# Attention weights and context laid out turned by the host, their turning on TensorE taken out

### What is the reference?

```python
# B, TQ, TK, D, H = 2, 1024, 2048, 512, 16
def attention(x_q, ctx, mask):
    Q, K, V = x_q @ Wq.T + bq, ctx @ Wk.T + bk, ctx @ Wv.T + bv      # 16 heads of 32
    scores = where(mask, -inf, Q @ K.T / sqrt(32))
    return (softmax(scores) @ V) @ Wo.T + bo
x = x + attention(layernorm(x), ctx_1024, mask)
h = layernorm(x)
return x + routed_top2(h) + shared(h)     # silu(h @ w1) * (h @ w3) @ w2 for each expert
```

### Which lines change?

The host lays each attention weight out as (128, 4, 512), with the contraction index on partitions, and each tile of 128 context rows as its transpose. The load writes the weights straight into `wt` and the context into `ctx_sb`, which the projections read. The turnings on TensorE and the copies on ScalarE are gone. Wo is loaded after the first context load and awaited at the output projection. SyncE waits for the V projection, where it waited for the context's turning, before it loads expert weights into the buffer that holds the context.

```diff
-ENTRY = """next x_turn, next kv_turn 0, old o_turn, next kv_turn 1, next q_proj, next q_rest, old o_proj, next mask_rest,
+ENTRY = """next x_turn, old o_turn, next q_proj, next q_rest, old o_proj, next mask_rest,
            old h_norm, next kv 0, old h_turn, old router, next kv 1, old rank,
...
             def load_weights(i):
-                sp.dma_start(w_nat[:, i], (wq, wk, wv, wo)[i].rearrange("(c p) d -> p c d", p=P)).then_inc(weights_in[i], 16)
+                sp.dma_start(wt[:, i], (wq, wk, wv, wo)[i]).then_inc(weights_in[i], 16)
...
-            for i in range(2, 4):
-                load_weights(i)
+            load_weights(2)
...
                             sp.dma_start(dst, src).then_inc(ctx_in, 16)
+                        with sp.If(b == 0):
+                            load_weights(3)
                         mask_load(width, b * TB, first)
                         x_load(b * TB + 1, (b * TB + 1) * P)
 
-                        wait_apart(sp, ctx_ps, BASE + 2 * (b + 1), sp_waited)
+                        wait_apart(sp, v_ps, BASE + 2 * (b + 1), sp_waited)
                         load_experts(*shared, b * (SHARED // B), SHARED // B, shared_in)
                         load_experts(*routed, b * (EARLY // B), EARLY // B, early_in)
...
-            pool.wait_ge(wt_ps, 4 * DC)
             pool.wait_ge(small_in, 16 * 6)
...
-            for i in range(4 * DC):
-                w, c = divmod(i, DC)
-                if i % DC == 0:
-                    if w == 1:
-
-                        pe.wait_ge(scan_ok, B)
-                        nc.tensor.matmul(o_ps[0:1, 0:B * KTILES], ones_col[:], hidden.rearrange("p b k -> p (b k)"),
-                                         start=True, stop=True).then_inc(hidden_n, 1)
-                    pe.wait_ge(weights_in[w], 16)
-                if i >= 2:
-
-                    pe.wait_ge(wt_ok, i - 1)
-                for oc in range(DC):
-                    ins = nc.tensor.transpose(bank[i % 2][:, oc * P:(oc + 1) * P], w_nat[:, w, oc, c * P:(c + 1) * P], ident[:])
-                ins.then_inc(wt_ps, 1)
-
-            def kv_turn(n, to_ps, src, counts):
-                turn(to_ps, src).then_inc(ctx_ps, counts)
+            pe.wait_ge(scan_ok, B)
+            nc.tensor.matmul(o_ps[0:1, 0:B * KTILES], ones_col[:], hidden.rearrange("p b k -> p (b k)"),
+                             start=True, stop=True).then_inc(hidden_n, 1)
...
-                pe.wait_ge(ctx_ok, m + counts)
...
-                        kv_project(b * 2 + n * width.kv, bank[0], bank[1], ctx_t[n], width.kv)
+                        kv_project(b * 2 + n * width.kv, bank[0], bank[1], ctx_sb[n], width.kv)
...
                     if step == "o_proj":
+                        pe.wait_ge(weights_in[3], 16)
                         pe.wait_ge(ot_ok, t + 1)
...
-            pe.wait_ge(wt_ok, 4 * DC)
+            for i in range(3):
+                pe.wait_ge(weights_in[i], 16)
             attend(pe, kv_stage, tile)
...
-            for i in range(4 * DC):
-                act.wait_ge(wt_ps, i + 1)
-                nc.scalar.copy(wt[:, i // DC, i % DC, :], bank[i % 2]).then_inc(wt_ok, 1)
...
+        if name.startswith("L0_xattn_W"):
+            a = _np.ascontiguousarray(a.reshape(D, DC, P).transpose(2, 1, 0))
+        if name == "ctx_1024":
+            a = _np.ascontiguousarray(a.reshape(B, KTILES, P, DC, P).transpose(0, 1, 4, 3, 2).reshape(B, TK, D))
```

More of the change, by code:

```diff
@@ L140, in entry_order @@
 def entry_order(width):
-    left_out = [f"next kv_turn {width.ktiles}", f"next kv {width.ktiles}", f"next scores {width.ahead}"]
+    left_out = [f"next kv {width.ktiles}", f"next scores {width.ahead}"]
     return ",".join(entry for entry in ENTRY.split(",") if " ".join(entry.split()) not in left_out)
@@ L259, in build @@
         mask_all = [big[:, b * TB * TK // 4:(b + 1) * TB * TK // 4].bitcast(U32) for b in range(B)]
-        w_nat = acc[:, 0:4 * D * DC].rearrange("p (w c d) -> p w c d", w=4, c=DC)
         def carve(tensor):
@@ L286, in build @@
         ctx_sb = [shared_w[:, WEXP + i * D:WEXP + (i + 1) * D] for i in range(2)]
-        ctx_t = p_sb
         zeros = probs[:, 0:D]
@@ L344, in build @@
         scan_step, scan_ok, hidden_n, win_ok = sem("scan_step"), sem("scan_ok"), sem("hidden_n"), sem("win_ok")
-        wt_ps, wt_ok = sem("wt_ps"), sem("wt_ok")
-        ctx_ps, ctx_ok, k_ps, v_ps, k_ok, v_ok = (sem(n) for n in ("ctx_ps", "ctx_ok", "k_ps", "v_ps", "k_ok", "v_ok"))
+        k_ps, v_ps, k_ok, v_ok = (sem(n) for n in ("k_ps", "v_ps", "k_ok", "v_ok"))
         ln1_step, ln1_var, ln1_std, xn_ok = sem("ln1_step"), sem("ln1_var"), sem("ln1_std"), sem("xn_ok")
@@ L501, in _ @@
             with sp.Else():
+                load_weights(3)
                 with sp.Fori(0, B) as b:
                     with sp.Fori(0, KTILES) as n:
-                        sp.wait_ge(ctx_ps, BASE + b * KTILES + n)
+                        sp.wait_ge(v_ps, BASE + b * KTILES + n)
                         sp.dma_start(ctx_sb[0], ctx_rows[ds(b * TK + n * P, P), :]).then_inc(ctx_in, 16)
@@ L684, in _ @@
         def _(pe):
-            for s in (attended, ctx_ps, x_turned, r_turned, r_down):
+            for s in (attended, v_ps, x_turned, r_turned, r_down):
                 pe.sem_inc(s, BASE)
@@ L734, in kv_stage @@
                     pe.wait_ge(ctx_in, 16 * (b * KTILES + n + 1))
-                    kv_turn(0, p_ps[0], ctx_sb[0], 1)
-                    kv_project(b * KTILES + n, m_ps[:], p_ps[1][:], ctx_t[0], 1)
+                    kv_project(b * KTILES + n, m_ps[:], p_ps[1][:], ctx_sb[0], 1)
                 pe.wait_ge(k_ok, BASE + (b + 1) * KTILES)
@@ L744, in tile @@
                     r_to = bank[3] if first else r_bank[width]
-                    if step == "kv_turn":
+                    if step == "kv":
                         if n == 0:
                             pe.wait_ge(ctx_in, 16 * 2 * (b + 1))
-                        kv_turn(n, p_ps[n], ctx_sb[n], width.kv)
-                    if step == "kv":
-                        kv_project(b * 2 + n * width.kv, bank[0], bank[1], ctx_t[n], width.kv)
+                        kv_project(b * 2 + n * width.kv, bank[0], bank[1], ctx_sb[n], width.kv)
                     if step == "x_turn":
@@ L992, in _ @@
                            g_t[:].unsqueeze(1).to_broadcast([P, 2 * KPAD // D, D])).then_inc(pad_ok, 1)
-            for i in range(4 * DC):
-                act.wait_ge(wt_ps, i + 1)
-                nc.scalar.copy(wt[:, i // DC, i % DC, :], bank[i % 2]).then_inc(wt_ok, 1)
-            def ctx_copy(m, n, counts):
-                act.wait_ge(ctx_ps, BASE + m + counts)
-                nc.scalar.copy(ctx_t[n][:], p_ps[n][:]).then_inc(ctx_ok, counts)
             def kv_stage(b):
-                with act.Fori(0, KTILES) as n:
-                    ctx_copy(b * KTILES + n, 0, 1)
+                pass
             def tile(width, order, tiles, first=False, b=None):
                 for step, n, when, t in steps(order, tiles):
-                    if step == "kv_turn":
-                        ctx_copy(b * 2 + n * width.kv, n, width.kv)
                     if step == "x_turn":
@@ L1191, in kv_add @@
                     keys_narrow(n, m, counts).then_inc(k_ok, counts)
-                dve.wait_ge(v_ps, m + counts)
+                dve.wait_ge(v_ps, BASE + m + counts)
                 nc.vector.tensor_tensor(vals[width][:, ds(n * D, D)], v_bank, bv_row[:], ALU.add).then_inc(v_ok, counts)
```

### Where does the old version spend its time?

One profiled execution on the slowest core, in us unless ns is written; L12 is line 12 of the kernel. 1 busy time (PEld: TensorE's weight loads), 2 busy tenths in 40 slices (PEclk: granted clock), 3 DMA queues, 4 the chain that ended last, 5 costly groups with the idle time before them and its releaser, 6 DMA issues.

```text
span 855.4 us, 15537 instructions
## 1 busy us (share of the span) xinstructions
PE 752.2 (88%) x4270; PEld 607.6 (71%) x4271; DVE 512.1 (60%) x1611; ACT 254.7 (30%) x777; POOL 275.9 (32%) x275
## 2 busy tenths in 40 slices
PE   0779999996779999999997549999999998999996
PEld 0657777874658887888875427777777776888885
DVE  5165777675466566666662584444444447777775
ACT  3424444453114445444452002222222232000000
POOL 5114343331312231323311492960800005232230
PEclk9799999998889999999996679999999999999998
DMA  9540011110500001101200722753533223232232
GB/s 317 173 141 26 27 50 38 43 57 29 189 26 15 15 26 37 38 14 69 92 25 25 242 68 87 246 179 102 172 105 103 98 74 87 74 97 87 75 97 73
DMA packets 41026, 75.70 MB, mean 89 GB/s; under 512 B 7632, under 2 KB 13776, under 8 KB 40976
## 3 DMA queue, kind: packets, MB, share of 16 engines
q1 hardware_dynamic: 28224, 40.27, 14.7%
q0 software_dynamic: 7568, 25.43, 9.1%
q10 hardware_dynamic: 5184, 9.44, 3.0%
HBM read 48.65 MB, written 26.48 MB: 88 GB/s over the span
## 4 chain that ended last, share of the span: by engine, by line
PE 73%; DVE 8%; issue 7%; ACT 6%; SPq 2%; DMA 2%; POOL 1%; ACTq 0%; DVEq 0%; POOLq 0%
PE s_ps L911 12%; PE s_ps L947 9%; PE m_ps L781 7%; PE o_ps L845 6%; PE s_ps L806 6%; PE p_ps L837 6%; PE o_ps L964 5%; ACT probs L1024 5%; PE s_ps L775 4%; PE m_ps L931 3%; PE m_ps L775 3%; PE o_ps L931 3%; PE m_ps L690 3%; PE p_ps L690 2%; PE s_ps L721 1%
## 5 line engine op out<-in xcount | busy, mean ns | idle before, releaser
L1024 ACT ACTIVATE probs<-probs,neg_max 128x128 f32<-128x128 f32 (+1 forms) x256 | 113.6, 446 | 57.9 <-DVE neg_max L1238 57.8
L911 PE MATMUL s_ps<-big_r,q_r 128*128 x432 | 105.1, 399 | 0.8 <-DVE q_r L1414 0.6
L806 PE MATMUL s_ps<-big_r,q_r 128*128 128x512 f32 x288 | 95.1, 442 | 6.6 <-DVE bias_v L1193 5.5
L845 PEld LDWEIGHTS o_ps<-bias_v,p_sb 128*128 128x128 f32 x768 | 96.4, 196 | 3.4 <-DVE o_h L1262 2.3
L845 PE MATMUL o_ps<-bias_v,p_sb 128*128 128x32 f32 x768 | 97.8, 272 | 0.0
L911 PEld LDWEIGHTS s_ps<-big_r,q_r 128*128 128x128 f32 x432 | 81.0, 190 | 23.5 <-issue 7.1
L1238 DVE CUSTOM_DVE_ANT_0 probs<-s_ps,bias_v 128x128 f32<-128x128 f32 (+1 forms) x256 | 77.9, 354 | 31.0 <-PE s_ps L806 21.4
L621 POOL DMA_INDIRECT expert_in<-h_sb,slot_u x32 | 32.9, 1028 | 180.9 <-DVE slot_u L1298 176.0
L947 PE MATMUL s_ps<-big_r,q_r 128*128 128x512 f32 x336 | 80.2, 394 | 2.6 <-DVE big_r L1343 1.9
L837 PE MATMUL p_ps<-ident,probs 128*128 128x128 f32 x384 | 62.4, 287 | 16.2 <-ACT probs L1024 14.5
L947 PEld LDWEIGHTS s_ps<-big_r,q_r 128*128 128x128 f32 x336 | 62.0, 188 | 16.1 <-DVE big_r L1343 2.7
(11 more groups left out here) (228 smaller groups left out, 1328.2 us busy)
## 6 DMA issues: line engine op xcount, KB each, us to landing
expert_out<-probs ACTq DMA_DIRECT2D x36, 256.0 KB, 2.0
big<-in_L_ffn_routed_w_dram SPq DMA_DIRECT2D x12, 512.0 KB, 7.4
big<-in_L_ffn_routed_w_dram POOLq DMA_DIRECT2D x12, 512.0 KB, 5.7
x_sb<-expert_in SPq DMA_DIRECT2D x19, 256.0 KB, 2.6
xn<-expert_in SPq DMA_DIRECT2D x19, 256.0 KB, 2.9
x_sb<-in_x_dram SPq DMA_DIRECT2D x17, 256.0 KB, 2.6
big<-in_mask_BxSxS_bk_dram SPq DMA_DIRECT2D x4, 1024.0 KB, 10.3
out_dram<-acc SPq DMA_DIRECT2D x16, 256.0 KB, 2.0
```

The lines of the kernel that those rows point to most:

```text
L806: ins = nc.tensor.matmul(bank[n % width.banks].rearrange("p (h k) -> p h k", h=width.hpg), q_part[i][:, h0 // 4 * P:(h0 // 4 + 1) * P], k_ ...
L845: ins = nc.tensor.matmul(o_ps[:, h * DH:(h + 1) * DH], p_sb[n % 2][:, k * P:(k + 1) * P], vals[width][:, tile_k * D + h * DH:tile_k * D + ...
L911: ins = nc.tensor.matmul(bank[k], row_part[k][i][:, c * P:(c + 1) * P], big_r[:, ds(at[k] + (ring_at[j] + c * 2 * F), 2 * F)], start=c == ...
L1024: nc.scalar.activation(p, p, ACT.Exp, bias=neg_max[:, s:s + 1], scale=-1.0, accum_out=row_sum[:, s:s + 1]).then_inc(exp_ok, 1)
```

### What were the times without the change?

| what | value |
|---|---|
| median of 3 runs | 857.64 us (857.4 to 862.64) |
| span of the profiled execution | 855.4 us |
| TensorE busy (PE) | 752.2 us, 88% |
| TensorE weight loads (PEld) | 607.6 us, 71% |
| VectorE busy | 512.1 us, 60% |
| ScalarE busy | 254.7 us, 30% |
| GpSimd busy | 275.9 us, 32% |
| moved by DMA in the first of 40 slices (21.4 us each) | 317 GB/s, engines 90% busy or more |
| first 20 us: PE busy | 0.00 us |
| 20 to 40 us: PE busy, granted clock | 14.24 us, 0.85 |

### What was predicted before the run?

The start of the program was taken to bound the kernel where the change acts. Start 8.9 us plus second batch's context turns 1.8 made 10.7, less 1 for a late x tile: 857.6 - 9.7 = 848 us, range 845 to 852.

### What happened to the run time?

Slower: a run takes 0.54% more time than it did.

With the change the kernel took 866.1 us (median of 20 runs, 859.41 to 869.7); in 20 runs of its own the kernel before took 861.1 (853.24 to 870.76; the 857.64 above was the median of three of them). The ratio is 1.0054, interval 1.0031 to 1.0078: slower by half a per cent. Times in this document are medians of all runs; ratios and intervals leave out the few runs that were over 1.5% slower than the fastest of the same kernel.

A forecast was written before the change was run, and what follows sets the result against it.

The forecast's parts named there:

- The start: Program start up to the first x turn: that turn at 28.9 us instead of 37.84, 8.9 us saved, between 6.9 and 9.9.
- Everything behind shifts forward whole: All work behind the start: it moves earlier by the full saving, 857.6 - 9.7 = 848 us.
- The move of the expert weights: First batch: 3 MB issued only after the V projection, the next x tile behind them, perhaps late for VectorE; 1 us taken off.
- The 1.8 us of the second batch's context turns: Second batch: eight of twelve context turns, 226 ns each, go from a TensorE with little idle time there; 1.8 us saved.
- The way to slower: Both batches: 10 us of expert weights stall VectorE, and with it TensorE, whole; 867 us; slower by over 1% 0.03.

### Why was the prediction wrong?

Forecast were 848 us (845 to 852), 9.7 us off 857.6; measured were 866.1 us against 861.1 in as many runs of the kernel before, ratio 1.0054. The main cause: by the third of the 16 tiles TensorE has given the gain of the start back. It falls from 2.4 to 1.2 GHz in the first tile (granted clock 0.50 from 53.2 to 66.8 us in one profile and from 47.3 to 67.8 us in a second, where the kernel before had 1.00), and it stands there for 0.95 and 4.28 us, waiting for its own instructions, on DMA engines that the change had filled with expert weights at that moment. With TensorE's waits at the two batches' entries filled with turns of the identity matrix that nothing reads, the changed kernel took 859.1 us, ratio 0.9973; with the first batch's expert weights loaded early instead, 861.4 us, ratio 1.0003; with neither, 1.0054 and 1.0053.

- **The start: right, with a size that rested on one profile.** The window's table was to come 2.05 us earlier (it came 1.94 earlier, 27.59 to 25.65), the weight Wv to land at 26.5 us (about 26.0: issued at 19.76, 6.2 us to landing) and the first x turn at 28.9 us: it came at 28.61 and, in a second profile, 28.79. The 8.9 us of gain were counted from 37.84, where the kernel before had its first x turn in that profile; in a second profile it had it at 34.96. So the first Q projection began 9.2 us earlier than in the first profile before, but 6.2 us earlier when the second profiles of both are compared.
- **"Everything behind shifts forward whole": the step that failed.** At the third tile's Q projection the changed kernel stood at 83.83 and 84.38 us in two profiles, the kernel before at 85.09 and 82.23. The sum left every duration behind the start as it was, while TensorE came to that work with another history. In the kernel before, TensorE's wait for VectorE to split K (2.79 and 2.78 us) passed at full clock in both profiles. With the change the clock fell at 46.3 us, in a wait of 2.93 us, and in the second profile at 47.3 us, 0.8 us behind a wait of 3.65 us. In the first of these profiles it was back from 49.7 to 53.2 us and fell again while TensorE stood in mid-tile. The Trainium skill (TensorE: Matmul & The Clock Gate, "HAM oscillation — how this bites in real kernels") describes a kernel whose TensorE is throttled again in its waits for data and starts each following stretch cold; the traces agree in that these falls lie in a wait or a stand, or just behind one, and that the work behind them runs slow, with 6.53 us for a Q projection that takes 3.82.
- **The move of the expert weights was priced for the wrong victim.** The prediction feared the x tile queued behind them and took off 1 us; the tile did come 2.58 us late for VectorE, but with it loaded first the ratio was still 1.0046. What suffered was TensorE's code. In four profiles with the whole change and the waits not filled TensorE stood 0.95, 4.28, 4.21 and 3.56 us in mid-tile; in the two of the kernel before, and with the weights loaded early while TensorE's program stayed the same, it did not stand. Each of these stands ended 1.30 to 1.38 us after a 16 KB packet of the instruction queue q8 had landed; in two profiles of the change that packet began at 51.06 and 53.87 us, and with the weights loaded early at 48.06. The Trainium skill (Runtime: NRT & Kernel Launch, "Instruction fetch mechanics") says that each sequencer fetches its next block of instructions through a DMA queue of its own while it executes, at a cost mostly hidden. In the first tile no cost shows in six of the eleven profiles; in the other five TensorE stood. Full DMA engines are not the only way to that: the kernel before with its waits filled stood 1.68 us while the DMA share was 0.08.
- **The 1.8 us of the second batch's context turns: not on the path.** In the first profiles TensorE began that entry 3.7 us earlier (214.83 for 218.51), but VectorE stands for 10.80 us before and 11.06 with the change at the branch into that batch's form, and began at 222.60 for 223.01. These are VectorE's first rows in that batch, before:

```profile
223.01 0.69 DVE L1093 BATCH_NORM_STATS2 ln<-x_sb 128x6 f32<-128x512 f32 x1 [10.80 <-issue]
```

  and with the change:

```profile
222.60 0.69 DVE L1062 BATCH_NORM_STATS2 ln<-x_sb 128x6 f32<-128x512 f32 x1 [11.06 <-issue]
```

  The time that TensorE saved in this entry became a wait and, with it, another fall, which begins between 237.0 and 243.5 us in all five profiles with the whole change and the waits not filled, and in neither of the kernel before. The second K projection of this batch was 3.81 us without a wait before, and with the change:

```profile
237.03 5.47 PE L702 MATMUL s_ps<-shared_w,big 128*128 128x128 f32 x32 [2.17 <-DVE big_r L1152]
```

- **The way to slower.** The 867 us named for it lies near the measured 866.1, but by another mechanism: VectorE's wait for the x tile, on which it stood, could be taken away without any gain.

What stays open: how the loss divides between the wait and the code. Filling the waits also moved TensorE's code, whose 16 KB packet then landed at 41.96 us, ahead of the expert weights, so the fill may have acted on both; and its interval (0.9939 to 1.0006) overlaps that of the weights loaded early (0.9973 to 1.0034). Nor is it settled why the kernel before keeps the clock through the wait for the split of K. In four profiles the clock held through this wait, which took 2.78 or 2.79 us (the kernel before twice, the context alone changed, the change with turns at the start); in the four in which it fell in the wait or within 1.4 us behind it, the wait took 2.93 to 3.74 us (the change twice, with the x tile loaded first, with the weights loaded early). No run varied the length of the wait by itself. With 112 idle turns put at the start, the clock held through the wait but fell at 57.3 us, in a stand of 3.56 us; with the context alone changed and the weights still turned it fell at 60.1 us with no stand. With the waits filled in the kernel before, nothing was gained (1.0036).

Open too is the second batch. The changed kernel with its waits filled was 8.4 and 5.5 us ahead of the two profiles of the kernel before at the first batch's last Q projection, but 3.1 and 0.0 us at the second batch's second tile; so even with the first tile mended the forecast of 848 us was not reached (859.1), and no run separates what takes the lead there.

### What carries over to other kernels?

Work taken from an engine ahead of a wait does not bring its time forward until the next engines in the chain, the code and the clock have been followed through the wait: look for the first milestone behind it at which the lead is still whole. A load moved later is to be checked against everything that uses the DMA engines at its new place, instruction blocks included. Where a change removes TensorE work, read the granted clock of the stretches behind it, and check it against the durations of like matmuls, before matmul durations are carried over.

### What was not expected of the hardware?

TensorE stayed at the granted clock 0.50 from 56 to 66 us while it was busy for 10.00 of 10.00 us: dense work alone did not bring the clock back in that stretch. And one kernel's profiles differ by chance: the kernel before took 394.6 us from its last attention matmul to the end in one profile and 401.0 in the other; about half of that is two products of the shared experts that ran at half clock in the other (7.33 for 5.75 and 7.36 for 5.76 us). The first of these in the profile before

```profile
716.58 5.75 PE L947 MATMUL s_ps<-big_r,q_r 128*128 128x512 f32 x24 [1.91 <-DVE big_r L1343]
```

and in the second profile of the same kernel:

```profile
716.79 7.33 PE L947 MATMUL s_ps<-big_r,q_r 128*128 128x512 f32 x24 [1.91 <-DVE big_r L1343]
```

A difference of 5 us between two single profiles can be no more than this; the ratios over many runs, and milestones that recur in several profiles, carry the verdicts here.
